# A mixture-of-experts stage cut into 48 tiles of 512 slots and nine of 256, in place of 56 tiles of 512

## The chip, the cores and the metric

The kernel runs on one core of one Trainium2 chip. The metric is the device time of one execution in microseconds (us), median of several runs. A core has a matrix engine (TensorE, PE in the profile, with its weight loads as PEld), VectorE (DVE), ScalarE (ACT), GpSimd (POOL), SyncE (SP, which here only issues transfers), and 16 DMA engines that they share. Each engine runs its own instruction stream in order, and the streams meet at semaphores.

## The reference, cut to what matters

The program pools patches of 64 images to 64 x 196 = 12,544 rows (tokens) of 192 numbers, applies a linear-attention block, and then a feed-forward layer in which each token goes to two of eight experts:

```python
def _L0_ffn_ref(x, Wg, W1, b1, W2, b2):
    gate_scores = jnp.einsum('bsd,de->bse', x, Wg)          # 8 experts
    topk_scores, topk_idx = jax.lax.top_k(gate_scores, 2)
    topk_probs = jax.nn.softmax(topk_scores, axis=-1)
    h = jax.nn.gelu(jnp.einsum('bsd,edh->bseh', x, W1) + b1, approximate=False)   # 192 -> 384
    y = jnp.einsum('bseh,eho->bseo', h, W2) + b2                                   # 384 -> 192
    y_sel = jnp.take_along_axis(y, topk_idx[..., None], axis=2)
    return jnp.sum(topk_probs[..., None] * y_sel, axis=2)
...
h = h + _L0_ffn_ref(_layernorm(h, axis=-1), ...)
```

All numbers are 32-bit floats. With T = 12,544 tokens there are 2T = 25,088 pairs of a token and an expert.

## The kernel before, in words

Pooling takes about the first 390 us, attention and the gate's scores run to about 990 us, the expert stage to 1514 us, and the sum of the two experts' rows with the store of the result is the rest. The change touches the expert stage alone, with the small tables that steer it.

**Slots.** GpSimd scatters each token's row (192 numbers and 8 more: mean and scale, two destinations, two probabilities, the first expert) to the DRAM tensor slots_d, once for each of its two experts. Every expert has a region of REG = T + 512 rows there, so its tokens lie in a row, in the order in which they came.

**Tiles.** The expert stage walks over tiles of ST = 512 slots of one expert. How many tokens an expert has is known only at run time, but the number of tiles is fixed: 56, enough for any distribution, since 2T + 8 x 511 slots hold every split. For tile n a table in SBUF, where, gives its first row in slots_d and its expert, and eno the expert's number for the comparison in the weights. Two tables fill it, both computed by VectorE in table(dve, k, part) with short dependent instructions on 8 numbers: the first (k = 0), before the stage, for the EARLY = 28 tiles that can be filled with the tokens gated by then; the second (k = 1), during tiles 8 and 9, for the other 28. A tile past its expert's tokens works on filler rows.

**One tile.** SP loads the tile's rows (load_x, 400 KB), W1 of the expert (load_w1, three transfers) and b1, W2, b2 (load_w2, three), each into one of two slots (s = n % 2). VectorE normalises the rows (centred, L1763, four instructions of 128 x 192). TensorE transposes them (turn, L1636 and L1638, eight). ScalarE and VectorE split the transposed rows and W1 each into a rounded high part and the remainder (ScalarE: highs, L1715 to L1718, and weight_high, L1725; VectorE: turned, L1771, and weight_low, L1787 and L1789). These halves, xtr and w1r, have only one buffer each, so they are made for tile n+1 only when the hidden matmuls of tile n have read theirs. TensorE's hidden is 3 x 5 matmuls of 512 columns (L1653 to L1657), ScalarE puts Gelu on each third (tile, L1705), TensorE's output is 12 matmuls (L1666; the trace has two records for each), VectorE adds b2 (results, L1800), ScalarE multiplies by the probability (weighted, L1698, four), and GpSimd scatters the 512 rows to y_d in four indirect DMAs (send, L1854).

**Order.** It is written out by hand. TensorE: hidden(n), turn(n+1), output(n). ScalarE: the three Gelus of n with weighted(n-1) behind the first, then highs(n+1), weight_high(n+1). VectorE: turned(n+1) (with four instructions on 128 x 4 numbers for destinations and probabilities, L1775 to L1782), weight_low(n+1), results(n), centred(n+2). SP: for each tile two values read from where, then load_x, load_w1, a wait for the results of tile n-2 (L1617), load_w2. GpSimd also scatters tokens to slots_d during the first 28 tiles. Most tiles are in loops over pairs; the first few and the last stand in straight-line code.

## Time and profile before

| | us |
|---|---|
| runs before, median of 3 | 1604.6 |
| lowest and highest | 1603.04, 1608.93 |
| the profiled execution, its whole time | 1603.72 |
| its span, first to last instruction | 1602.0 |
| PE busy in the span | 1155.7 (72%) |
| DVE busy | 1145.3 (71%) |
| ACT busy | 808.1 (50%) |
| POOL busy | 652.0 (41%) |

The profiled execution is 0.9 us under the median. Busy shares are means over stages with different limits, so the rows below look at the expert stage by itself: from the first hidden matmul at 1013.9 us to the first load of the last stage at 1514.4 us.

### The profile page before, as it was taken

The numbers are of one execution on the slowest core, as the hardware profiler recorded it, in microseconds if no ns is written. First come the engines' busy times: TensorE is split into PE (matmuls) and PEld (weight loads), VectorE is DVE, ScalarE is ACT, GpSimd is POOL, SyncE is SP. The second block draws the span as 40 slices with busy tenths as digits, with TensorE's granted clock in tenths as the row PEclk, the third lists the DMA queues.
The fourth block names the chain that finished last, engine by engine and source line by source line (L and its number), as shares of the span: only waits on it lengthen the run. The fifth ranks groups of instructions, "written<-read, shape, count | busy, mean of one in ns | idle before, by whom it ended". The sixth has DMA issues, their size and how long they took to land. (4 is left out here: it accounts for less than half of the span.)

```text
span 1602.0 us, 28090 instructions
## 1 busy us (share of the span) xinstructions
PE 1155.7 (72%) x7909; PEld 943.0 (59%) x7909; DVE 1145.3 (71%) x2540; ACT 808.1 (50%) x2225; POOL 652.0 (41%) x691
## 2 busy tenths in 40 slices
PE   0303243245789999999999996799999999999500
PEld 0203122133458777877778775688888888888400
DVE  5685988989766878778787884477565655656385
ACT  1433323343146666666666663466666666676300
POOL 6000000000123267777777776365676444444300
PEclk9999999999999999999999999799999999999855
DMA  9999999997000111111111111566777666666399
GB/s 379 426 425 381 401 404 422 370 425 272 3 1 2 53 64 40 41 39 39 42 39 41 38 41 41 153 200 190 239 230 210 188 189 179 188 175 184 121 345 334
DMA packets 150891, 302.45 MB, mean 189 GB/s; under 512 B 53105, under 2 KB 117027, under 8 KB 140067
## 3 DMA queue, kind: packets, MB, share of 16 engines
q1 hardware_dynamic: 100012, 244.46, 42.8%
q0 software_dynamic: 23280, 42.66, 8.0%
q10 hardware_dynamic: 27527, 14.48, 3.0%
q8 instruction: 31, 0.51, 0.1%
q14 instruction: 41, 0.34, 0.1%
HBM read 242.30 MB, written 58.88 MB: 188 GB/s over the span
## 5 line engine op out<-in xcount | busy, mean ns | idle before, releaser
L1854 POOL DMA_INDIRECT y_d<-work x224 | 217.4, 971 | 230.7 <-ACT work L1698 175.4
L1043 DVE TENSOR_REDUCE h<-h 128x14 f32<-128x3584 f32 x63 | 244.5, 3881 | 73.8 <-DMA h<-in_x_dram 73.8
L473 POOL DMA_INDIRECT slots_d<-h,work x256 | 251.8, 983 | 68.3 <-issue 64.5
L1666 PE MATMUL p_qt<-us,work 128*128 128x192 f32 x1344 | 231.8, 329 | 14.3 <-issue 14.3
L1666 PEld LDWEIGHTS p_qt<-us,work 128*128 128x128 f32 x1344 | 216.9, 190 | 27.8 <-issue 27.8
L848 ACT ACTIVATE h<-h 128x256 f32<-128x256 f32 x294 | 117.4, 400 | 228.9 <-DMA h<-in_x_dram 122.4
L780 POOL TENSOR_TENSOR work<-work 98x528 f32<-98x528 f32 x128 | 136.3, 1065 | 142.1 <-ACT work L950 77.6
L1771 DVE TENSOR_TENSOR xtr<-p_kd,xtr 128x512 fp32r<-128x512 f32 x112 | 71.7, 682 | 141.0 <-ACT xtr L1715 141.0
L1489 PE MATMUL p_qt<-kuw,work 128*98 128x104 f32 x1536 | 147.8, 253 | 1.2 <-ACT work L960 1.2
L1489 PEld LDWEIGHTS p_qt<-kuw,work 128*98 128x98 f32 x1536 | 145.7, 165 | 3.1 <-ACT kuw L933 1.3
L1705 ACT ACTIVATE work<-p_qk,work 128x512 f32<-128x512 f32 x56 | 38.6, 690 | 159.2 <-PE p_qk L1657 156.3
L960 ACT ACTIVATE work<-p_qt 88x392 f32<-88x392 f32 x192 | 90.4, 487 | 10.4 <-PE p_qt L1456 9.9
L945 ACT ACTIVATE work<-p_kd,kmx 98x528 f32<-98x528 f32 x128 | 90.0, 703 | 0.0
L1182 DVE TENSOR_REDUCE qm<-p_qd 98x12 f32<-98x528 f32 x128 | 89.3, 698 | 0.2 <-PE p_qd L1438 0.2
L747 POOL COPY work<-work 98x384 bf16<-98x384 bf16 (+1 forms) x5 | 3.7, 736 | 207.9 <-DVE work L1129 207.9
L1177 DVE TENSOR_REDUCE ss<-work 98x24 f32<-98x384 f32 x128 | 70.5, 550 | 24.1 <-ACT work L941 23.4
L1368 PE MATMUL p_qd<-w,us 128*112 128x264 bf16 x112 | 38.2, 445 | 67.4 <-DVE h L1143 67.4
L1698 ACT ACTIVATE work<-work 128x192 f32<-128x192 f32 x224 | 83.0, 445 | 5.3 <-DVE work L1800 5.3
L1763 DVE TENSOR_SCALAR work<-work 128x192 f32<-128x192 f32 x224 | 71.3, 382 | 16.5 <-DMA work<-slots_d 16.5
L979 ACT CAST us<-p_qd 36x196 f32 (+1 forms) x64 | 20.1, 314 | 119.6 <-PE p_qd L1509 119.6
L599 POOL DMA_DIRECT2D work<-pooled_d x4 | 2.7, 674 | 183.0 <-DMA pooled_d<-h 102.3
L1324 PE MATMUL p_qk<-h,work 12*98 12x12 f32 x192 | 33.9, 315 | 56.4 <-DMA work<-pooled_d 56.3
(289 smaller groups left out, 2847.9 us busy)
## 6 DMA issues: line engine op xcount, KB each, us to landing
h<-in_x_dram SPq DMA_DIRECT2D x84, 1792.0 KB, 13.1
work<-slots_d SPq DMA_DIRECT2D x56, 400.0 KB, 3.6
work<-y_d SPq DMA_DIRECT2D x64, 294.0 KB
us<-in_L_ffn_W_dram SPq DMA_DIRECT2D x56, 288.0 KB
us<-in_L_ffn_W_dram SPq DMA_DIRECT2D x56, 192.0 KB
us<-in_L_ffn_W_dram SPq DMA_DIRECT2D x112, 96.0 KB
out_dram<-h ACTq DMA_DIRECT2D x32, 294.0 KB
work<-in_L_ffn_b_dram SPq DMA_DIRECT2D x56, 96.0 KB
```

The costliest lines, as they stand in the source:

```text
L473: pool.indirect_dma_start(out=slots_d[:, :], out_offset=bass.IndirectOffsetOnAxis(ap=hbi[:, k, n:n + 1], axis=0), in_=h2v[:, n, :], in_off ...
L780: pool.tensor_tensor(e, e, d.unsqueeze(3).to_broadcast([HT, 2, NH // 2, M]), ALU.mult)\
L848: op = act.activation(part[:, j], part[:, j], ACT.Copy, accum_out=strips[:, r % RING, 3, j:j + 1])
L945: act.activation(ek[:, s, t, :, 0:HALF], p_kd[0:HT, :, 0:HALF], ACT.Exp, bias=kmx[0:HT, 2:3]).then_inc(ek_done, 1)
L960: act.activation(eqt[0:PM, s, 2 * r:2 * r + 2, :], p_qt[0:PM, r % 2, 0:2 * TOK].rearrange("p (a t) -> p a t", a=2), ACT.Exp).then_inc(eq_d ...
L1043: dve.tensor_reduce(strips[:, r % RING, s, :], xt[:, s, :].rearrange("p (k j l) -> p j k l", k=PATCH, l=PATCH), AX.XY, ALU.add).then_inc(p ...
L1182: dve.tensor_reduce(qm[:, s, t, :].rearrange("p (g h) -> p g h", g=2), p_qd[0:HT, :, 0:HALF].rearrange("p g (h m) -> p g h m", m=M), AX.X, ...
L1489: mm = pe.matmul(p_qt[0:HT, 1, col:col + WIN], eqt[:, s, p, HT * t:HT * t + HT], kuw[:, s, at0:at0 + WIN], start=(p == 0), stop=(p == PAIR ...
L1666: mm = pe.matmul(p_qt[:, q // 2, D * (q % 2):D * (q % 2) + D], hid[:, m, 128 * q:128 * q + 128], w2t[:, s, m, :], start=(m == 0), stop=(m ...
L1698: act.activation(ys[:, s, q, :], ys[:, s, q, :], ACT.Copy, scale=ypr[:, s, q, 1:2])\
L1771: dve.tensor_tensor(xtr[rows, 1, c, :], p_kd[rows, c, :], xtr[rows, 0, c, :].bitcast(F32), ALU.subtract).then_inc(xt_done, 1)
L1854: pool.indirect_dma_start(out=y_d[:, :], out_offset=bass.IndirectOffsetOnAxis(ap=ydst[:, s, q:q + 1], axis=0), in_=ys[:, s, q, :], in_offs ...
```

## The change

The number of tiles of 512 slots goes from 56 to 48, and SMALL = (2T + 8 x 255) // 256 - 96 = 9 tiles of SH = 256 slots stand behind them. 48 x 512 + 9 x 256 = 26,880 slots in place of 28,672. The second table now serves tiles 28 to 47: it gives an expert one more tile of 512 only if over 256 of its tokens are left. A third table gives what is left to the tiles of 256. The steps of the tables are regrouped (helpers counts, regions, shares), and the second and third are worked out during tiles 8 to 11 in place of 8 and 9; the work on VectorE in tile 8 grows by four short instructions.

A small tile does each step of a large one with half the slots: two normalising instructions, four transposes, the same 15 hidden matmuls with 256 columns, six output matmuls, Gelu on 128 x 256, one addition on 128 x 384, two weightings, two scatters. The weights of the expert are loaded and split whole, as for a large tile: 128 x 768 numbers on ScalarE and two instructions on VectorE. The small tiles stand in straight-line code behind the loops, and there the weights are split ahead of the rows.

```diff
+SH = ST // 2
+ETILES = 48
+SMALL = (2 * T + NE * (SH - 1)) // SH - 2 * ETILES
+TILES = ETILES + SMALL
+EARLY = 28
...
-        TABLED = (17, 38)
+        TABLED = (17, 42, 61)
...
+            unit = (ST, ST, SH)[k]
+            half = (unit - 1) / (2.0 * unit)
...
+                    counts(2, c[:, 1, :], (SH - 1.0) / ST - half)
+                    steps(7)
+                    regions(7, taken)
+                    shares(11, ETILES - EARLY, all_taken)
+                    steps(14)
+                    dve.tensor_tensor(all_taken, all_taken, taken, ALU.add).then_inc(tab_d, 1)
+                else:
+                    dve.scalar_tensor_tensor(out=c[:, 1, :], in0=all_taken, scalar=-float(ST), in1=cx[:, 1, 0, :], ...
+                    counts(1, c[:, 1, :], half)
+                    steps(6)
+                    regions(6, all_taken)
...
+        def blocks(n):
+            return SQ if not isinstance(n, int) or n < ETILES else SQ // 2
...
                 tiles(EARLY, ETILES)                                    # SP
+                sp.wait_ge(tab_d, TABLED[2])
+                for n in range(ETILES, TILES):
+                    row, e = place(n)
+                    sp.wait_ge(ypr_done, 2 * n - 2)
+                    load_x(row, n % 2, blocks(n))
+                    sp.wait_ge(w1_lo, 2 * n - 2)
+                    load_w1(e, n % 2)
+                    sp.wait_ge(ys_b, n - 1)
+                    load_w2(e, n % 2)
...
-                hidden(ETILES - 1)                                      # TensorE
-                output(ETILES - 1, ETILES // 2 - 1, 1)
+                for n in range(ETILES - 1, TILES):
+                    hidden(n)
+                    if n + 1 < TILES:
+                        turn(n + 1, (n + 1) // 2, (n + 1) % 2)
+                    output(n, n // 2, n % 2)
...
-                tile(ETILES - 1, ETILES // 2 - 1, 1)                    # ScalarE
-                weighted(ETILES - 1, 1)
+                for n in range(ETILES, TILES):
+                    tile(n - 1, (n - 1) // 2, 1 - n % 2)
+                    weight_high(n, n // 2, n % 2)
+                    highs(n)
+                tile(TILES - 1, (TILES - 1) // 2, (TILES - 1) % 2)
+                weighted(TILES - 1, (TILES - 1) % 2)
...
-                turned(ETILES - 1, 1)                                   # VectorE
-                weight_low(ETILES - 1, 1)
-                results(ETILES - 2, ETILES // 2 - 1, 0)
-                results(ETILES - 1, ETILES // 2 - 1, 1)
+                for n in range(ETILES - 2, TILES):
+                    if n + 1 < ETILES:
+                        turned(n + 1, (n + 1) % 2)
+                        weight_low(n + 1, (n + 1) % 2)
+                    elif n + 1 < TILES:
+                        weight_low(n + 1, (n + 1) % 2)
+                        turned(n + 1, (n + 1) % 2)
+                    results(n, n // 2, n % 2)
+                    if n + 2 < TILES:
+                        centred(n + 2, (n + 2) // 2, n % 2)
...
+                for n in range(ETILES, TILES):                          # GpSimd
+                    send(n, n % 2)
```

ScalarE, one tile before, inside the loop: from weighted on a tile to the split of the next tile's rows and W1 (us is the loaded W1, p_kd the transposed rows).

```order
L1698 ACTIVATE work<-work 128x192 x4
L1705 ACTIVATE work<-p_m,work 128x512
L1704 REGISTER_ALU
L1705 ACTIVATE work<-p_qd,work 128x512
L1712 REGISTER_ALU
L1714 REGISTER_ALU
L1715 CAST xtr<-p_kd 128x512
L1716 CAST xtr<-p_kd 64x512
L1717 REGISTER_ALU
L1718 CAST xtr<-xtr 64x512
L1725 CAST w1r<-us 128x768
```

ScalarE, one small tile after, in the same place of the cycle.

```order
L1758 ACTIVATE work<-p_qk,work 128x256
L1750 ACTIVATE work<-work 128x192 x2
L1758 ACTIVATE work<-p_m,work 128x256
L1758 ACTIVATE work<-p_qd,work 128x256
L1779 CAST w1r<-us 128x768
L1769 CAST xtr<-p_kd 128x256
L1770 CAST xtr<-p_kd 64x256
L1772 CAST xtr<-xtr 64x256
```

The instructions are the same in kind, all but the one on 128 x 768 are shorter, weighted is two in place of four, and the split of W1 has moved ahead of that of the rows.

VectorE, the last tile's preparation before, with the previous tile's result behind it (L1771 is turned, L1787 and L1789 weight_low, L1800 results).

```order
L1771 TENSOR_TENSOR xtr<-p_kd,xtr 128x512
L1771 TENSOR_TENSOR xtr<-p_kd,xtr 64x512
L1775 TENSOR_SCALAR work<-work 128x4
L1778 SCALAR_TENSOR_TENSOR work<-work 128x4
L1780 TENSOR_TENSOR work<-work 128x4
L1782 TENSOR_TENSOR work<-work 128x4
L1787 TENSOR_TENSOR w1r<-us,w1r 128x384
L1789 TENSOR_TENSOR w1r<-us,w1r 64x384
L1798 CAST work<-work 128x4
L1800 TENSOR_TENSOR work<-p_qt,work 128x768
```

VectorE, one small tile after, in the same place (L1847 and L1849 weight_low, L1831 turned, L1861 results, L1821 centred).

```order
L1847 TENSOR_TENSOR w1r<-us,w1r 128x384
L1849 TENSOR_TENSOR w1r<-us,w1r 64x384
L1831 TENSOR_TENSOR xtr<-p_kd,xtr 128x256
L1831 TENSOR_TENSOR xtr<-p_kd,xtr 64x256
L1835 TENSOR_SCALAR work<-work 128x2
L1838 SCALAR_TENSOR_TENSOR work<-work 128x2
L1840 TENSOR_TENSOR work<-work 128x2
L1842 TENSOR_TENSOR work<-work 128x2
L1859 CAST work<-work 128x2
L1861 TENSOR_TENSOR work<-p_qt,work 128x384
```

The two instructions on W1 keep their shape and have moved ahead of the two on the rows, which are half as wide.

## Rows read from the trace of the kernel before

**Rows 1.** Windows: us, busy (count) of PE PEld DVE ACT POOL, clock, DMA share, GB/s.

```profile
280.00:320.00 40.00, 10.70 (x34) 4.34 (x34) 36.69 (x23) 11.74 (x58) 0.61 (x1) 1.00 0.99 368
...
993.00:1005.00 12.00, 0.00 (x0) 0.00 (x0) 0.24 (x1) 0.00 (x0) 4.05 (x6) 0.55 0.19 54
...
1026.00:1426.00 400.00, 388.40 (x2160) 345.19 (x2159) 252.73 (x705) 263.54 (x509) 224.35 (x234) 1.00 0.67 200
```

**Rows 2.** Timeline of PE, one tile (start us, us, operation), and two later tile starts.

```profile
1304.28 0.49 PE L1653 MATMUL p_qk<-xtr,w1r 128*128 128x512 f32 x1
...
1305.30 0.39 PE L1657 MATMUL p_qk<-xtr,w1r 128*128 128x512 f32 x1
...
1307.81 0.60 PE L1636 MATMUL p_kd<-ident,work 128*128 128x128 f32 x4
...
1309.05 4.14 PE L1666 MATMUL p_qt<-us,work 128*128 128x192 f32 x24 [0.21 <-issue]
...
1425.88 0.49 PE L1653 MATMUL p_qk<-xtr,w1r 128*128 128x512 f32 x1
...
1495.37 0.53 PE L1653 MATMUL p_qk<-xtr,w1r 128*128 128x512 f32 x1
```

**Rows 3.** Timeline of ACT in the same tile.

```profile
1305.73 0.69 ACT L1705 ACTIVATE work<-p_qk,work 128x512 f32<-128x512 f32 x1 [2.87 <-PE p_qk L1657]
...
1306.32 1.48 ACT L1698 ACTIVATE work<-work 128x192 f32<-128x192 f32 x4
...
1307.71 0.67 ACT L1705 ACTIVATE work<-p_m,work 128x512 f32<-128x512 f32 x1
...
1308.28 0.68 ACT L1705 ACTIVATE work<-p_qd,work 128x512 f32<-128x512 f32 x1
...
1310.69 0.83 ACT L1725 CAST w1r<-us 128x768 fp32r<-128x768 f32 x1
```

**Rows 4.** Timeline of DVE in the same tile.

```profile
1309.58 1.28 DVE L1771 TENSOR_TENSOR xtr<-p_kd,xtr 128x512 fp32r<-128x512 f32 x2 [2.65 <-ACT xtr L1715]
...
1311.56 0.56 DVE L1787 TENSOR_TENSOR w1r<-us,w1r 128x384 fp32r<-128x384 f32 x1
...
1312.14 0.56 DVE L1789 TENSOR_TENSOR w1r<-us,w1r 64x384 fp32r<-64x384 f32 x1
...
1313.31 0.95 DVE L1800 TENSOR_TENSOR work<-p_qt,work 128x768 f32<-128x768 f32 x1
```

**Rows 5.** Timeline of SP, first tiles, and of ACT behind it.

```profile
1001.64 0.36 SPq L1582 DMA_DIRECT2D work<-slots_d  x1
...
1004.12 0.45 SPq L1592 DMA_DIRECT2D work<-in_L_ffn_b_dram  x1
...
1006.33 0.83 ACT L1725 CAST w1r<-us 128x768 fp32r<-128x768 f32 x1 [15.87 <-DMA us<-in_L_ffn_W_dram]
...
1006.95 0.35 SPq L1582 DMA_DIRECT2D work<-slots_d  x1
```

**Rows 6.** Waits of SP, 1290 to 1480 us: us in total, times, longest.

```profile
SPq L1617 <- DVE work L1800: 62.0, 22, 3.0
```

**Rows 7.** Timeline of PE in the first tile, at the lower clock.

```profile
1006.06 1.12 PE L1636 MATMUL p_kd<-ident,work 128*128 128x128 f32 x4 [16.13 <-DVE work L1763]
```

**Rows 8.** Timeline of the last tile: PE, POOL, SP.

```profile
1500.23 4.14 PE L1666 MATMUL p_qt<-us,work 128*128 128x192 f32 x24 [1.14 <-issue]
...
1506.74 0.97 POOL L1854 DMA_INDIRECT y_d<-work  x1 [3.24 <-ACT work L1698]
...
1510.55 0.96 POOL L1854 DMA_INDIRECT y_d<-work  x1 [0.30 <-issue]
...
1514.38 0.80 SPq L1886 DMA_DIRECT2D work<-y_d  x2
```

**Rows 9.** Timeline of DVE behind the second table's first part.

```profile
1099.35 0.17 DVE L523 SCALAR_TENSOR_TENSOR work<-work 128x8 f32<-128x8 f32 x1
...
1100.78 1.28 DVE L1771 TENSOR_TENSOR xtr<-p_kd,xtr 128x512 fp32r<-128x512 f32 x2 [1.26 <-ACT xtr L1715]
```

More of the change, by code:

```diff
@@ L490, in table, with shares @@
+            def shares(at, most, to):
+                dve.tensor_scalar(c[:, 7, :], c[:, 4, :], float(most), None, ALU.min).then_inc(tab_d, 1)
+                steps(at + 1)
+                dve.tensor_tensor(to[:, 1:NE], c[:, 7, 1:NE], c[:, 7, 0:NE - 1], ALU.subtract).then_inc(tab_d, 1)
+                dve.tensor_copy(to[:, 0:1], c[:, 7, 0:1]).then_inc(tab_d, 1)
             if part == 0:
-                dve.tensor_tensor(c[:, 0, :], seen[:, :], tabf[:, NE:2 * NE], ALU.subtract).then_inc(tab_d, 1)
@@ L508, in table @@
+                    counts(1, c[:, 0, :], -half)
+                    steps(6)
+                    shares(6, EARLY, taken)
+                elif k == 1:
+                    dve.tensor_tensor(c[:, 0, :], seen[:, :], tabf[:, NE:2 * NE], ALU.subtract).then_inc(tab_d, 1)
+                    steps(1)
                     dve.scalar_tensor_tensor(out=c[:, 1, :], in0=taken, scalar=-float(ST), in1=c[:, 0, :],
                                              op0=ALU.mult, op1=ALU.add).then_inc(tab_d, 1)
-                    steps(2)
@@ L540, in table @@
+                dve.tensor_scalar(where[:, TILES + first:TILES + last], tj[0:1, 0, 0:n], NE - 1.0, None,
                                   ALU.min).then_inc(tab_d, 1)
-                dve.tensor_scalar(eno[:, at], tj[:, 0], -1.0, float(NE), ALU.mult, ALU.add).then_inc(tab_d, 1)
+                dve.tensor_scalar(eno[:, at], tj[:, 0, 0:n], -1.0, float(NE), ALU.mult, ALU.add).then_inc(tab_d, 1)
                 steps(p + 6)
@@ L1630, in turn @@
                 def turn(n, i, s, first=False):
-                    pe.wait_ge(xn_done, SQ * n + SQ)
+                    nq = blocks(n)
+                    pe.wait_ge(xn_done, before(n) + nq)
                     if not first:
                         pe.wait_ge(xt_done, 2 * n)
-                    for q in range(SQ):
+                    for q in range(nq):
                         pe.transpose(p_kd[:, 0, 128 * q:128 * q + 128], xin[:, s, q, 0:128], ident[:, :])
-                    for q in range(SQ):
+                    for q in range(nq):
                         mm = pe.transpose(p_kd[0:DB, 1, 128 * q:128 * q + 128], xin[:, s, q, 128:D], ident[:, :])
@@ L1663, in output @@
                         pe.wait_ge(ys_b, n)
-                    for q in range(SQ):
+                    for q in range(blocks(n)):
                         for m in range(3):
@@ L1696, in weighted @@
                     act.wait_ge(ys_b, n + 1)
-                    for q in range(SQ):
+                    for q in range(blocks(n)):
                         act.activation(ys[:, s, q, :], ys[:, s, q, :], ACT.Copy, scale=ypr[:, s, q, 1:2])\
@@ L1761, in centred @@
                     dve.wait_ge(x_ld[s], 16 * i + 16)
-                    for q in range(SQ):
+                    for q in range(blocks(n)):
                         dve.tensor_scalar(xin[:, s, q, 0:D], xin[:, s, q, 0:D], xin[:, s, q, W_MEAN:W_MEAN + 1],
@@ L1767, in turned @@
                     dve.wait_ge(xt_ps, n + 1)
+                    nq = blocks(n)
+                    w = 128 * nq
                     for c in range(2):
@@ L1821, in step @@
                     centred(n + 2, i + 1, s)
-                for n in range(2, 10):
+                for n in range(2, 12):
                     step(n, n // 2, n % 2)
@@ L1850, in send @@
                     pool.wait_ge(ydst_done, n + 1)
-                    for q in range(SQ):
-                        pool.wait_ge(ys_done, SQ * n + q + 1)
+                    for q in range(blocks(n)):
+                        pool.wait_ge(ys_done, before(n) + q + 1)
                         pool.sem_inc(sent, 1)
@@ L1873, in _ @@
                         send(2 * i + s, s)
-                for s in range(2):
-                    pool.wait_ge(ys_out[s], 64 * (ETILES // 2))
+                for n in range(ETILES, TILES):
+                    send(n, n % 2)
+                for n in range(TILES, TILES + 2):
+                    pool.wait_ge(ys_out[n % 2], landed(n, n // 2))
         y_v = y_d[0:2 * T, :].rearrange("(b p m) n -> b p (m n)", p=HT, m=4)
```

166 lines of the change are left out of this document (84 added, 82 removed).

## The prediction

> **What bounds the kernel now.** I read three views in this order: the busy time by windows, to find the engine that is full in the expert stage; the timeline of one tile on each engine, for durations and for who starts late; and the waits of SP, for the slack of the queue that loads the weights. The windows say that TensorE is busy 388.4 of 400 us between 1026 and 1426 us, at the full clock, with VectorE and ScalarE at about 65% [rows 1]. In the timeline the hidden matmuls of a tile begin at 1304.28 and those of tile 47 at 1425.88, 14 tiles later: 8.69 us a tile, and eight more end at 1495.37, 69.5 us later [rows 2]. TensorE has one hole in it, between the end of the transposes and the output matmuls. So 56 tiles cost 56 periods, and the price of a tile is TensorE's.
>
> **What goes.** H(n) is the start of the hidden matmuls of tile n. Before, H(47) to H(55) is 69.5 us, and from H(55) to the first load of the last stage 1514.38 - 1495.37 = 19.0 us [rows 2, 8]. Nothing up to H(47) gets shorter. So the question is how long nine small steps take in place of eight large ones, and how long the last tile takes to drain.
>
> **TensorE in a small tile.** A hidden matmul of 512 columns starts every 0.23 us: (1305.30 - 1304.28) over four, less 0.1 for the first [rows 2]. With 256 columns I take half, 0.12, and 15 of them and the first one's 0.1 make 1.9. The trace has no such matmul of 256 columns; the bounds are 0.11, which is what a transpose of 128 columns with a load of the same size shows (1307.81, four in 0.6 with the pipeline's 0.27 at the end), and 0.23, no gain at all [rows 2]. Transposes and the hole, 1307.81 to 1309.05, lose 0.44 of 1.24. Output is half of 3.9 (1309.05 to the next tile's start at 1304.28 + 8.69 = 1312.97), that is 1.95. TensorE needs 1.9 + 0.8 + 1.95 = 4.65 us for a small tile. If it stayed the bound, nine steps would take 42 us, but it does not.
>
> **The chain that takes its place.** xtr and w1r have one buffer each, so the split for tile n+1 starts only behind the hidden matmuls of tile n, and on ScalarE behind its Gelus. In a small tile, from H(n):
> - First Gelu: 1305.73 - 1304.28 = 1.45 before, less five half matmuls and a shorter last one: 0.90 [rows 2, 3].
> - Gelu, from one to the next: 1306.32 - 1305.73 = 0.59. The instruction on 768 columns takes 0.83 and one weighting of 192 columns 0.35, so 256 columns are worth 0.48 x 256 / 576 = 0.2: 0.39 [rows 3].
> - weighted: four in 1307.71 - 1306.32 = 1.39, two in 0.69 [rows 3].
> - The second Gelu, 1308.28 - 1307.71 = 0.57 before, 0.37 now, and the third the same [rows 3].
> - The split of W1 keeps its size: 0.83 on ScalarE [rows 3], 0.03 to VectorE, and 1311.56 to 1312.70 = 1.14 there [rows 4]. The three casts of the rows on ScalarE lie beside this 1.14.
> - turned: two in 1.28; VectorE's 384 columns less (0.56 beside 0.95) are 0.39, so 256 less are 0.27, twice: 0.74 [rows 4], and 0.1 to TensorE.
>
> The sum is 0.90 + 0.39 + 0.69 + 0.74 + 0.83 + 0.03 + 1.14 + 0.74 + 0.10 = 5.56 us. The bounds: if every instruction scaled fully with its columns, about 5.2; if the half instructions cost what whole ones do, 0.6 more for the Gelus, 0.5 for the first matmuls, 0.54 for turned: 7.2. I take 5.56, since each size lies between two that the rows show. Weighted is not late: VectorE finishes the result 0.70 (1310.86 to 1311.56) + 0.55 behind turned, at H(n) + 1.15, and ScalarE reaches it at 1.29 [rows 4].
>
> **SP and the weights.** Two steps of this kernel hang on SP's queue: the result of tile n-2 (at H(n-1) + 1.15) lets SP issue b1 of tile n; from that issue to the rows of tile n+1 it is 1006.95 - 1004.12 = 2.83 us in straight code, and from the issue of a tile's rows to ScalarE's work on its W1 1006.33 - 1001.64 = 4.69 [rows 5]. With 0.2 for the wake-up and 2.84 from that work to H(n+1), two periods cannot be shorter than 1.15 + 0.2 + 2.83 + 4.69 + 2.84 = 11.7, so one is not under 5.86. The rows are half as many now: 200 KB less at the 368 GB/s of a full DMA stretch [rows 1] is 0.5 us, and the bound falls to 5.6. The two chains meet, so I take 5.8 for a small period. Before, SP waited 62.0 / 22 = 2.8 us a tile for results [rows 6], so none of this showed.
>
> **The sum.** H(47) to H(48): a full tile less 0.44 of transposes, 8.25. H(48) to H(49): ScalarE still has four weightings of the large tile 47, from 1.29 to 2.68, then 0.74 + 0.83 + 0.03 + 1.14 + 0.74 + 0.1: 6.3. Seven periods of 5.8: 40.6. Together 55.2 (rounded up) against 69.5, a gain of 14.3. The end: from H(56) the third Gelu ends at 2.85, output starts at 2.95 and takes 4.14 - 2.0 [rows 8], to 5.1; to the first send it was 1506.74 - 1504.37 = 2.37, now 0.4 less for the smaller result, to 7.1; the first send to the load of the last stage was 7.64, less two sends of 1.27 (a third of 1510.55 - 1506.74) 5.1, so 12.2 against 19.0: a gain of 6.8 [rows 8]. In all 21.1 us from the profiled execution's 1603.7: 1582.6. Its time lies 0.9 under the median of the runs, so I say 1583.
>
> **Costed at nothing.** The four more short instructions in tile 8 (0.17 and a wait each, 0.8) go into the 1.26 us for which VectorE waited there; if that cover were gone, they cost their 0.8 once [rows 9]. The third table falls in tiles 10 and 11, which had no such work. The wait of SP for it stands ahead of tile 48's loads, some 300 us after it is met. GpSimd has two sends of 1.27 in a period of 5.8.
>
> **Rivals.**
> - *The queue and the DMA engines take over.* W1 arrives later than in the first tile, because it queues behind W2, b2 and the scatters. With 1.3 us more landing a period is (11.7 + 1.3) / 2 = 6.5: 7 x 0.7 = 4.9 more, 1587.5; with twice that, 1592. For it: the bound of 5.86 is above the first chain. Against it: a small tile moves 200 + 384 + 97 + 288 + 197 KB = 1.17 MB (the rows, W1, b2, W2, y), 201 GB/s at 5.8 us, just what the DMA engines carried up to 1426 us at a share of 0.67 [rows 1].
> - *The matmuls don't get shorter*, because each weight load must be waited for. The third Gelu then waits for the fifteenth matmul, ends near 4.1 in place of 2.8, and a period is 6.9: with 1.3 more in the last tile 1592. Against it: the transposes with the same load [rows 2].
> - *The clock falls, and the kernel is slower.* With two thirds of its work gone from each period TensorE pauses between groups. At half clock (1.2 GHz of 2.4) a small tile costs TensorE what a large one costs now: in the first tile four transposes took 1.12, not 0.60 [rows 7]. Hidden 3.5, the third Gelu to 4.3, output to 8.3: 8.25 + 8.7 + 7 x 8.3 = 75, and 15.9 for the end: 2.5 us slower than before, 1606. It decides from a period of 8.0, and with the clock as it is from 8.8 (21.1 / 7 over 5.8). Against it: between 280 and 320 us TensorE was busy 10.7 of 40 us and the clock stayed full; it fell between 993 and 1005 us, where TensorE did nothing at all [rows 1]. The forecast has pauses of about 1 us.
>
> The Trainium skill ("TensorE: Matmul & The Clock Gate", section "HAM oscillation — how this bites in real kernels") speaks against this change: short groups of matmuls with waits between them may run each group at the half clock, and thin tiles are better padded to 512. By that rule the sum is the 1606 of the last rival; by the windows above it is 1583. I give the windows more weight.
>
> **How the numbers follow.** Forecast 0.64, with its own range 1578 to 1587; queue and DMA 0.17; matmuls 0.07; clock 0.05; 0.07 for what I have not named, such as stalls of the straight-line code. The range 1577 to 1594 takes in the first three. Half a per cent, 8 us, is about what a measurement tells from no change; faster than that are the first three cases: 0.88; within it, most of the clock's case and of the unnamed 0.08; slower 0.04.
>
> **What would show it.** The hidden matmuls' starts: 6.3 after tile 48, then 5.6 to 5.9 apart, and TensorE waiting for VectorE's turned ahead of each. The first to fail would be the cover of W1: ScalarE idle before its split of W1 with a DMA named would mean the queue; a pitch over 0.13 in the 256-column matmuls the second rival; a granted clock under 1.00 between H(48) and H(56) the third. A start of tile 47 other than 1425.9 would make the zeros wrong.

## The result and the profile after

| | before | changed |
|---|---|---|
| median, us | 1605.6 | 1595.9 |
| lowest and highest | 1603.04, 1608.93 | 1591.99, 1598.46 |
| runs | 5 | 5 |
| profiled execution, its span | 1603.72, 1602.0 | 1591.99, 1590.2 |

The ratio is 0.9936, 95% interval 0.9921 to 0.9952: 9.7 us faster, where the forecast said 21 and its range ended at 1594. The direction was right and less than half of the size came. The profiled execution is the fastest of the five, 3.9 us under their median, where the kernel before's is 1.9 under its own: what follows from its trace accounts for 1591.99 and not for 1595.9.

The windows of the changed kernel (us, then busy time and count of PE, PEld, DVE, ACT, POOL, granted clock, DMA share, GB/s):

```profile
1026.00:1426.00 400.00, 388.36 (x2161) 345.23 (x2160) 255.85 (x728) 262.91 (x508) 224.31 (x234) 1.00 0.67 200
1434.00:1482.00 48.00, 37.86 (x249) 33.14 (x247) 28.65 (x92) 29.65 (x74) 18.25 (x18) 1.00 0.69 191
1483.00:1503.00 20.00, 3.57 (x24) 3.10 (x22) 1.06 (x3) 2.69 (x7) 3.83 (x4) 0.74 0.06 20
```

The large tiles are as they were [rows 1]. In the small tiles TensorE is busy 79% of the time, and the clock stayed at 1.00. The third window holds the end of the last tile and behind it a hole: over 10 us with nothing in it, on any engine.

PE of the changed kernel (start us, us, operation, idle time before it): the end of tile 47, the start of 48, and one small tile.

```profile
1425.13 0.53 PE L1702 MATMUL p_qk<-xtr,w1r 128*128 128x512 f32 x1
...
1430.00 4.14 PE L1715 MATMUL p_qt<-us,work 128*128 128x192 f32 x24 [0.68 <-issue]
1433.84 0.42 PE L1702 MATMUL p_qk<-xtr,w1r 128*128 128x256 f32 x1
...
1440.23 0.36 PE L1702 MATMUL p_qk<-xtr,w1r 128*128 128x256 f32 x1 [0.49 <-issue]
1440.42 0.28 PE L1703 MATMUL p_qk<-xtr,w1r 128*128 128x256 f32 x1
1440.54 0.28 PE L1704 MATMUL p_qk<-xtr,w1r 128*128 128x256 f32 x1
...
1443.14 2.19 PE L1715 MATMUL p_qt<-us,work 128*128 128x192 f32 x12 [0.46 <-issue]
1445.94 0.36 PE L1702 MATMUL p_qk<-xtr,w1r 128*128 128x256 f32 x1 [0.61 <-issue]
...
1448.94 0.44 PE L1684 MATMUL p_kd<-ident,work 128*128 128x128 f32 x2 [0.98 <-DVE work L1821]
...
1452.41 0.36 PE L1702 MATMUL p_qk<-xtr,w1r 128*128 128x256 f32 x1 [0.86 <-DVE xtr L1831]
```

H(47), the start of the hidden matmuls of tile 47, is 1425.13. The steps from one H to the next (from unrounded times) are 8.70, 6.39, and then 5.71, 6.47, 5.60, 6.93, 5.59, 5.96, 5.87 (mean 6.02). The 256-column matmuls are 0.12 apart. The waits of ACT, DVE and SP between 1433 and 1482 us (us in total, times, longest) say what the longer steps waited for:

```profile
ACT w1r L1779 <- DMA us<-in_L_ffn_W_dram: 2.2, 3, 1.2
```

```profile
DVE work L1821 <- DMA work<-slots_d: 3.1, 5, 1.2
```

```profile
SPq L1630 <- DVE work L1861: 8.3, 7, 3.6
```

These answer to [rows 6]: SP still waits for results, but W1 and the rows now land late in some tiles. ACT's timeline has one at 1449.52, in the 6.47 us step (L1779 is weight_high; its duration is that of [rows 3]):

```profile
1443.05 0.83 ACT L1779 CAST w1r<-us 128x768 fp32r<-128x768 f32 x1
...
1449.52 0.83 ACT L1779 CAST w1r<-us 128x768 fp32r<-128x768 f32 x1 [0.77 <-DMA us<-in_L_ffn_W_dram]
```

**The hole at the end.** H(56) is 1482.36. POOL's last sends, and SP's first load of the last stage (compare [rows 8]):

```profile
1489.43 0.96 POOL L1921 DMA_INDIRECT y_d<-work  x1 [2.30 <-ACT work L1750]
1490.70 0.96 POOL L1921 DMA_INDIRECT y_d<-work  x1 [0.30 <-issue]
```

```profile
1502.56 1.67 SPq L1955 DMA_DIRECT2D work<-y_d  x4
```

From the end of the last send, 1491.66, to that load it is 10.9 us; before it was 2.9 (1510.55 + 0.96 to 1514.38). What stands in between is shown by neither the busy times nor the waits. It shows when one asks for the line of the block whose end lies there, L1609 (`with nc.Block() as block:` of the expert stage), and for the records of the engines' sequencers (name, count, shortest/median/longest in ns, first and last start in us):

```profile
L1609 SPq DRAIN  x1: 128/128/128, 1479.2 to 1479.2; - x1
L1609 PEldq DRAIN  x1: 2065/2065/2065, 1485.4 to 1485.4; - x1
L1609 DVEq DRAIN  x1: 666/666/666, 1487.5 to 1487.5; - x1
L1609 ACTq DRAIN  x1: 827/827/827, 1488.2 to 1488.2; - x1
...
L1609 POOLq DRAIN  x1: 9045/9045/9045, 1493.3 to 1493.3; - x1
```

Of the kernel before, the same line (L1571 there):

```profile
L1571 POOLq DRAIN  x1: 1042/1042/1042, 1513.1 to 1513.1; - x1
```

### The profile page after: what moved, and what is told of

Its sections match the earlier page's. It is cut to its first block and busy times, and to the rows that moved or that the text cites. A ratio compares the mean times of both kernels' runs of the same rounds, so it can differ in the third digit from the quotient of the medians.

```text
span 1590.2 us, 27638 instructions
## 1 busy us (share of the span) xinstructions
PE 1130.2 (71%) x7812; PEld 920.4 (58%) x7812; DVE 1139.3 (72%) x2559; ACT 794.1 (50%) x2218; POOL 639.5 (40%) x677
## 5 line engine op out<-in xcount | busy, mean ns | idle before, releaser
L1921 POOL DMA_INDIRECT y_d<-work x210 | 205.0, 976 | 223.1 <-ACT work L1750 174.5
L1715 PE MATMUL p_qt<-us,work 128*128 128x192 f32 x1260 | 218.2, 329 | 15.5 <-issue 15.4
L1715 PEld LDWEIGHTS p_qt<-us,work 128*128 128x128 f32 x1260 | 203.2, 190 | 28.5 <-issue 28.5
L818 POOL TENSOR_TENSOR work<-work 98x528 f32<-98x528 f32 x128 | 136.3, 1065 | 141.7 <-ACT work L988 77.3
L1831 DVE TENSOR_TENSOR xtr<-p_kd,xtr 128x512 fp32r<-128x512 f32 (+1 forms) x114 | 68.2, 640 | 116.1 <-ACT xtr L1769 115.9
L1758 ACT ACTIVATE work<-p_qk,work 128x512 f32<-128x512 f32 (+1 forms) x57 | 37.4, 656 | 155.5 <-PE p_qk L1706 155.5
L1821 DVE TENSOR_SCALAR work<-work 128x192 f32<-128x192 f32 x210 | 67.3, 382 | 18.5 <-DMA work<-slots_d 18.4
L1750 ACT ACTIVATE work<-work 128x192 f32<-128x192 f32 x210 | 78.3, 445 | 3.0 <-DVE work L1861 3.0
```

The lines of the kernel that those rows point to most:

```text
L818: pool.tensor_tensor(e, e, d.unsqueeze(3).to_broadcast([HT, 2, NH // 2, M]), ALU.mult)\
L1715: mm = pe.matmul(p_qt[:, q // 2, D * (q % 2):D * (q % 2) + D], hid[:, m, 128 * q:128 * q + 128], w2t[:, s, m, :], start=(m == 0), stop=(m ...
L1750: act.activation(ys[:, s, q, :], ys[:, s, q, :], ACT.Copy, scale=ypr[:, s, q, 1:2])\
L1921: pool.indirect_dma_start(out=y_d[:, :], out_offset=bass.IndirectOffsetOnAxis(ap=ydst[:, s, q:q + 1], axis=0), in_=ys[:, s, q, :], in_offs ...
```

## The experiments

Two questions: what sets the length of that DRAIN, and what makes a small step 6.02 and not 5.6 or 5.8. Theory A: it depends on how many indirect scatters GpSimd has issued; B and C put it down to the code or the place of the last sends. Theory E came later, from the runs: GpSimd owes some work for each indirect scatter, and pays for it either on the way, where it may be hidden, or in a DRAIN. Each was run beside the kernel before, whose median was 1604.0 us beside experiments 1, 2, 3 and 9, 1606.2 beside 4 and 10, 1606.6 beside 5, 6, 8 and 11, and 1605.3 beside 7 and 12. Kernels from different groups are better compared by their ratios to it.

### 1. More scatters behind the small tiles (sends480)

The changed kernel with 14 more scatters, two behind the sends of each of the tiles 48 to 54, into a tensor of their own: 480 in the whole program, as many as the kernel before has.

```diff
+                        if at < 14:
+                            if at >= 2:
+                                pool.wait_ge(xs_out[q], 16 * (at // 2))
+                            pool.indirect_dma_start(
+                                out=(y_x0, y_x1)[q][:, :], ... in_=fill[:, 0, 0, 0:D], ...).then_inc(xs_out[q], 16)
```

> The changed kernel with 14 more indirect scatters on GpSimd (of a constant tile into a scratch tensor, one behind each scatter of small tiles 48 to 54), so that the whole program has 480 of them, as the kernel before had, in place of 466. All 14 are in straight-line code and end 12 us before the last scatter. In the changed kernel the stage ends late: GpSimd's DRAIN at the end of the block takes 9.05 us (1.04 before), and SP's first load of the last stage waits for it. Theory A (the DRAIN pays for the scatters since the last full group of 32: 480 is one past a group, 466 is 19 past one): DRAIN near 1.0 us, the time 8 us under the changed kernel's, 1587 to 1588, profiled span near 1582. Theory B (it pays 0.5 us for each scatter issued in straight-line code behind the last loop: 18 there, none before): 32 of them, DRAIN near 16 us, 7 us slower than the changed kernel. Theory C (the place of the block's end in the code, which must be fetched): DRAIN stays near 9 us, time unchanged.

Measured: 1586.1 us (1584.32 to 1587.5), ratio 0.9885 (0.9869 to 0.9902). From the last send's end to the first load it is 3.1 us (1493.97 to 1497.05), with this DRAIN:

```profile
L1612 POOLq DRAIN  x1: 1205/1205/1205, 1495.6 to 1495.6; - x1
```

A kernel that issues more near the end is faster than the changed one, by 10 us in the medians and 8 by the ratios (0.9885 and 0.9936), and its DRAIN is 7.8 us shorter. Theories B (16 us) and C (9 us) do not fit.

### 2. More scatters in the kernel before (before509)

```diff
+                        if q == 0 and (not isinstance(n, int) or n == EARLY - 1):
...
+                            pool.indirect_dma_start(
+                                out=y_x0[:, :], ... in_=fill[:, 0, 0, 0:D], ...).then_inc(xs_out[0], 16)
```

> The kernel before with 29 more indirect scatters on GpSimd (a constant tile into a scratch tensor), one in tile 27 and one in each of the 28 tiles of the loop, where GpSimd has over 3 us of slack a tile: 509 in all, 30 past a full group of 32. Theory A (groups of 32): the DRAIN at the end of the expert stage grows from 1.04 us to about 14 us (8.0 us for 18 scatters more gave 0.45 each), and the time with it to 1617. Theory B (scatters in straight-line code) and theory C (place of the code): DRAIN stays near 1 us, time 1604 to 1606.

Measured: one run, 1609.7 us, and a DRAIN of 3.74 us:

```profile
L1574 POOLq DRAIN  x1: 3737/3737/3737, 1515.4 to 1515.4; - x1
```

Longer than 1.04, as a count demands, but far from the number that A expected. That form of A is wrong.

### 3. The small sends in a loop (sendloop)

```diff
-                for n in range(ETILES, TILES):
-                    send(n, n % 2)
+                with pool.Fori(ETILES // 2, TILES // 2) as i:
+                    for s in range(2):
+                        send_small(pool, 2 * i + s, s, sent)
+                send(TILES - 1, (TILES - 1) % 2)
```

> The changed kernel with GpSimd's scatters of small tiles 48 to 55 in a loop over pairs, tile 56 behind it in straight-line code; their number is the same (466). Theory A (groups of 32): DRAIN stays at 9 us, time as the changed kernel's, 1592 to 1598. Theory B (0.5 us for each scatter in straight-line code behind the last loop, 2 here): DRAIN 1 to 2 us, 8 us faster. Theory C (place of the code): DRAIN changes in either direction, by what can't be said.

Measured: one run, 1597.2 us, and the DRAIN to the nanosecond as in the changed kernel:

```profile
L1618 POOLq DRAIN  x1: 9045/9045/9045, 1496.8 to 1496.8; - x1
```

The code around the sends does not matter; B and C fall.

### 4. The DRAIN by itself (drains)

All of the reference's work is left out. 29 blocks stand one behind the other, each with a given number of indirect scatters (128 rows of 192 numbers), each scatter landed before the block ends.

```python
COUNTS = (1, 2, 3, 4, 6, 8, 10, 12, 14, 15, 16, 17, 18, 20, 24, 28, 30, 31, 32, 33, 34, 48, 16, 18, 0, 1, 31, 9, 9)
for count in COUNTS:
    with nc.Block() as block:
        ... count times: wait for the landing of the one before the last, pool.indirect_dma_start(...)
        ... wait for all
```

> Only the disputed cost, the rest of the computation is left out: 29 blocks one after the other, in each GpSimd issues some indirect scatters of 128 rows x 192 numbers, waits for the last two to land, and the block ends with its DRAIN. Counts 1, 2, 3, 4, 6, 8, 10, 12, 14, 15, 16, 17, 18, 20, 24, 28, 30, 31, 32, 33, 34, 48, 16, 18, 0, 1, 31, 9, 9. Theory A as first put (the DRAIN pays 0.45 us for each scatter past a full group of 32) has lost its slope, since 509 scatters gave 3.7 us where it said 14. Theory A2: the DRAIN depends on the number of scatters since the last block's end (256 in the changed kernel, 270 with 14 more, 299 in the third), most at a full multiple of 16 (9 us) and falling by about 0.5 us for each one over, so 16, 32, 48 show some 9 us and 14, 30 about 1. Theory A3: it depends on the number since the start of the program (466, 480, 509), with the same law, so blocks of the same count (16 and 16, 18 and 18, 9 and 9) differ. Theory D: it is the time that GpSimd needs behind its last scatter for something else (no dependence on counts): all DRAINs alike.

Blocks of 1, 16, 48, again 16, and 0 scatters:

```profile
L122 POOLq DRAIN  x1: 131/131/131, 8.0 to 8.0; - x1
...
L122 POOLq DRAIN  x1: 1348/1348/1348, 152.4 to 152.4; - x1
...
L122 POOLq DRAIN  x1: 3957/3957/3957, 606.0 to 606.0; - x1
...
L122 POOLq DRAIN  x1: 1348/1348/1348, 632.7 to 632.7; - x1
...
L122 POOLq DRAIN  x1: 46/46/46, 661.4 to 661.4; - x1
```

The DRAIN takes 0.05 us + 0.0815 us for each scatter since the DRAIN before: (3957 - 1348) / 32 = 81.5 ns, (1348 - 131) / 15 = 81.1. It does not matter that nothing was in flight, nor how many scatters the program had issued in all: 16 cost 1348 ns after 75 others and after 406. This is theory E's price. The law was measured up to 48, and 3.96 us. A2 wanted some 9 us at 16, 32 and 48, A3 different times for equal counts, D the same time for all: none of them fits. The program has 490 scatters in all, and none of its pauses inside a block is over 0.37 us, at the 128th, 328th and 470th neither.

### 5. Four more scatters (sends470)

The edit of the first experiment with 4 in place of 14.

> The changed kernel with 4 more indirect scatters on GpSimd (a constant tile into a scratch tensor, behind the scatters of small tiles 48 and 49), 470 in all. The microbenchmark gave a DRAIN of 0.05 us + 0.08 us for each scatter since the last DRAIN. By that the changed kernel's 9.05 us are 110 scatters not yet cleaned up behind, of 256 in the stage, the kernel before's 1.04 are 12 of 270, and those with 480 and 509 scatters 14 and 45. In all three longer programs GpSimd stands still for 2.1 to 2.7 us more than its neighbours' 0.3 ahead of scatter 470 of the program. Theory E (GpSimd cleans up behind its scatters when its ring is full, which is at scatter 470, or else at the DRAIN, 0.08 us for each): with 470 the full ring comes just in time, DRAIN under 0.6 us and the time 8 to 9 us under the changed kernel's. Theory A2 (a count modulo 16 or 32): 260 in the stage is 4 past a multiple of 16 and 32: DRAIN about 7 us.

Measured: one run, 1590.1 us, and a DRAIN of 1.37 us. The end shrinks to 3.3 us (1495.41 to 1498.66), as E has it in direction; its number, under 0.6, was too low. The second form of A, which wanted 7 us, is wrong. So between 466 scatters and 470 the debt falls from that of 110, (9.05 - 0.05) / 0.0815, to that of 16. POOL's timeline shows where the rest went. In the kernel before, the pauses between two sends of one tile with nothing between them are 0.3 us, but for the two of the first and third row:

```profile
1206.34 0.96 POOL L1854 DMA_INDIRECT y_d<-work  x1 [2.01 <-issue]
...
1490.06 0.96 POOL L1854 DMA_INDIRECT y_d<-work  x1 [3.96 <-ACT work L1698]
1493.41 0.96 POOL L1854 DMA_INDIRECT y_d<-work  x1 [2.39 <-issue]
1494.67 0.96 POOL L1854 DMA_INDIRECT y_d<-work  x1 [0.31 <-issue]
```

Counted from the program's start, the scatters behind these two are the 328th and the 470th. The first pause is in every kernel at the same number. (A third, of 1.6 us, stands ahead of the 128th, in the attention part. It is in every kernel but the two that have DRAINs there, experiments 8 and 11, where it is 0.3 us: a DRAIN ahead of a pause takes it away.) The second is ahead of the 470th in all four kernels that have one and no DRAIN in the stage: 2.39 us before, 2.18 in the first experiment, 2.01 here, and 5.25 in the second experiment, where the usual pause at that place of a tile is 2.65. In sends480 it is this row:

```profile
1478.72 0.96 POOL L1931 DMA_INDIRECT y_x<-us,work  x1 [2.18 <-issue]
```

The changed kernel ends with its 466th scatter. It stops four short of the pause in which the others pay.

### 6. A DRAIN ahead of each tile's sends (drainstage)

```diff
                 def send(n, s):
+                    if not isinstance(n, int) or n >= EARLY:
+                        pool.drain()
                     pool.wait_ge(ydst_done, n + 1)
```

> The changed kernel with a DRAIN instruction on GpSimd ahead of the sends of each tile from tile 28 on, where GpSimd waits 3 to 4 us a tile anyway; no scatter is added. Theory E (0.08 us for each scatter since the last clean-up): each of these DRAINs costs 0.4 us of GpSimd's slack, the one at the end of the block falls from 9.05 to 0.3 us, the time is 8.5 to 9 us under the changed kernel's, 1587. Rival F (the DRAIN also waits for every transfer in flight, on any queue, or holds up the other engines): the extra ones cost 2 us and more each; that still fits the slack of GpSimd, but the scatters go late and VectorE waits for them; time no better than the changed kernel's.

Measured: 1588.1 us (1585.52 to 1589.63), ratio 0.9901 (0.9875 to 0.9927). The DRAINs in the stage take 3.4 to 8.4 us, since each also waits for the sends still queued ahead of it, and they lie in GpSimd's slack; the one at the block's end is nearly free, and the load of the last stage follows the last send by 2.1 us.

```profile
L1918 POOLq DRAIN  x29: 3366/5174/8415, 1265.3 to 1486.7; - x29
```

```profile
L1609 POOLq DRAIN  x1: 212/212/212, 1495.3 to 1495.3; - x1
```

No work of the computation was added or taken away, only the place of payment. This is the direct test of the cause. The gain is 7.8 us by the medians and 5.6 by the ratios, whose intervals just touch (0.9927 and 0.9921); of the times themselves none overlap (1585.5 to 1589.6, and 1592.0 to 1598.5). Rival F was right that a DRAIN here costs over 2 us, and wrong that the time would not be better.

### 7. One DRAIN only (onedrain)

```diff
+                    if isinstance(n, int) and n == ETILES:
+                        pool.drain()
```

> The changed kernel with one DRAIN on GpSimd ahead of the first send of tile 48, and none elsewhere in the stage. Theory E (GpSimd owes about 0.08 us for each indirect scatter since it last cleaned up, and pays where a DRAIN stands): the DRAIN at tile 48 pays for the 92 scatters of the 110 that were owed, 7.5 us or more with the sends still queued, the one at the block's end for the 18 small sends, 0.05 + 0.0815 x 18 = 1.52 us; the sends of tiles 48 and 49 run late by some 5 us, and that is caught up before the end. Last send to first load 3.5 us in place of 10.9, whole 1588 to 1590. Rival (it is the number of DRAINs in the stage, or that they stand in the second half's every tile, that made the earlier gain): the DRAIN at the end stays above 5 us and the time at 1594 to 1596. Rival H (the late sends hold ScalarE's weightings and so the matmuls): the end's DRAIN is 1.5 but periods behind tile 49 grow by 3 us or more together, 1592.

Measured: 1588.6 us (1587.9 to 1590.14), ratio 0.99 (0.9884 to 0.9917). POOL's timeline around the one DRAIN, which starts while the last two sends of tile 47 are still queued, and the two DRAINs by their lines:

```profile
1441.22 0.96 POOL L1923 DMA_INDIRECT y_d<-work  x1 [0.30 <-issue]
1452.10 0.96 POOL L1923 DMA_INDIRECT y_d<-work  x1 [9.92 <-issue]
```

```profile
L1918 POOLq DRAIN  x1: 12173/12173/12173, 1439.1 to 1439.1; - x1
```

```profile
L1609 POOLq DRAIN  x1: 1527/1527/1527, 1496.2 to 1496.2; - x1
```

The first ends at 1451.2, 9.1 us behind the last queued send's end at 1442.2; at the block's end 18 scatters cost 1.53, and the law of experiment 4 gives 1.52. The last send to the first load is 3.4 us. The rival with the number of DRAINs falls. Rival H is half right: the late sends held VectorE once for 2.9 us (`results`' destinations, waiting for the scatter of y), the steps behind tile 51 were 8.72 and 6.90, and H(49) to H(56) is 44.3 us in place of 42.1 (42.1 to 43.9 in the other kernels with SP's order unchanged); that did not undo the gain.

Those 9.1 us are more than the debt behind the 448th scatter, since a DRAIN with sends still queued ahead of it also waits for something behind the last of them. Experiment 6 shows how long, with 4 scatters since the DRAIN before, which cost 0.38 by the law:

```profile
1414.77 0.96 POOL L1923 DMA_INDIRECT y_d<-work  x1 [0.30 <-issue]
```

```profile
L1918 POOLq DRAIN  x1: 5548/5548/5548, 1412.7 to 1412.7; - x1
```

It ends at 1418.2, 2.5 us behind the end of the send. Over the 28 DRAINs there that have 2 or 4 scatters to pay for, it is 1.5 to 2.8 us (once 4.2), so 1.2 to 2.5 more than the law (once 4.0). If this comes on top of the debt, as an estimate 6.6 to 7.9 us of the 9.1 are debt, and the expected price of 92 scatters, 7.5, lies in that. The price from the 448th scatter to the 466th then grows by 1.2 to 2.5 us, and 18 scatters cost 1.5 by the law.

### 8. DRAINs in the attention part too (drainall)

The kernel of experiment 6 with a DRAIN ahead of each image's first scatter to slots_d:

```diff
                     rows = rows_of(b)
+                    if rows:
+                        pool.drain()
```

> As drainstage, and also a DRAIN ahead of the first scatter of each image in the attention stage. There the block ends with a DRAIN of 15.9 us in every kernel so far, 7.3 us of it behind the last scatter at 992 us, in which no engine works. Theory E: those 7.3 us fall to 1 to 2, so another 5.5 to 6 us less than drainstage, 1581. Rival G (the 7.3 us there are the landing of the last scatters and not their clean-up, or GpSimd has no slack in the attention stage and each DRAIN of 0.2 us delays the image): no gain beyond drainstage, or a loss of 0.2 us for each of 60 images.

Measured: 1612.9 us (1608.86 to 1619.06), ratio 1.0049 (1.0032 to 1.0066), slower. The DRAIN at the attention block's end falls from 15.9 us to 6.5, and ends 1.7 us behind the last scatter in place of 7.3, as theory E had it. But each of the 51 on the way lasts 1.5 us as a rule, and there GpSimd has no slack, since its multiplications (L818) are in the attention's chain:

```profile
L856 POOLq DRAIN  x51: 383/1506/7495, 568.2 to 1009.0; - x51
```

Most of the 1.5 us is a multiplication that is still queued when the DRAIN starts. This one starts at 628.63, and the DRAIN around it (628.58, 1.50 us) ends 0.4 us behind it:

```profile
628.63 1.06 POOL L818 TENSOR_TENSOR work<-work 98x528 f32<-98x528 f32 x1 [1.57 <-ACT work L990]
```

The first hidden matmul comes at 1039.4, some 25 us later. Rival G was right in kind, with 0.2 us for each of 60 images too low: paying early helps only where the engine has time.

### 9. SP's order turned (w1first)

The rows and W1 of tile n+1 ahead of the wait and of b1 and W2 of tile n, in the changed kernel:

```diff
+                e = rows_and_w1(ETILES)
                 for n in range(ETILES, TILES):
+                    e_next = rows_and_w1(n + 1) if n + 1 < TILES else None
                     sp.wait_ge(ys_b, n - 1)
                     load_w2(e, n % 2)
+                    e = e_next
```

> The changed kernel with SP's order for the small tiles turned: rows and W1 of tile n+1 are issued ahead of b1, W2, b2 of tile n, so that W1 no longer queues behind the wait for the result of tile n-2. Theory W (the periods over 5.6 us, up to 6.93, are W1 or the rows landing late): all periods of the small tiles fall to 5.56 to 5.75 us, ScalarE no longer waits for the W1 transfer, H(56) - H(49) falls from 42.1 to 39.5 us: 2 to 3 us faster than the changed kernel, with the DRAIN at 9 us as before. Rival (the weights' path only moves: W2 and b1 become late in W1's place): ScalarE waits ahead of the first Gelu, periods stay at a mean of 6.0 and the time does not change.

Measured: 1595.2 us (1593.17 to 1595.82), ratio 0.9942 (0.9925 to 0.9958), as the changed kernel. No wait for W1 is left on ScalarE, and this one has come (between 1433 and 1490 us):

```profile
ACT work L1763 <- DMA work<-in_L_ffn_b_dram: 13.2, 4, 4.6
```

The steps behind tile 49 are 5.61, 7.64, 6.14, 5.78, 8.54, 6.15, 6.26, their mean 6.59. The lateness moved from W1 to b1, and in this profile it grew; the profiled execution, 1595.82, is 3.8 us above the changed kernel's, while the medians are alike.

### 10. The table's values read early (placeearly)

```diff
-                    row, e = place(n)
                     sp.wait_ge(ypr_done, 2 * n - 2)
                     load_x(row, n % 2, blocks(n))
                     sp.wait_ge(w1_lo, 2 * n - 2)
                     load_w1(e, n % 2)
+                    row, e_next = place(n + 1) if n + 1 < TILES else (None, None)
                     sp.wait_ge(ys_b, n - 1)
                     load_w2(e, n % 2)
```

> The changed kernel with one edit on SP: the two values of tile n+1 are read from the table ahead of SP's wait for the result of tile n-2 and the loads of W2 for tile n, in place of behind them. SP's way from the issue of b1 of tile n to the rows of tile n+1 falls from 2.83 us to about 1.6. Theory W2 (the late W1 is SP's round of table reads and six issues, and turning its order only moved the lateness to b1 and W2): the bound of two periods falls from 11.7 to 10.5 us, the periods from 6.0 in the mean to 5.6 to 5.7, H(56) - H(49) from 42.1 to 39.5: 2.5 us faster than the changed kernel, DRAIN at 9.05 as before. Rival (W1 is late because the DMA engines are full): ScalarE still waits for it, periods stay near 6.0.

Measured: 1592.4 us (1591.83 to 1598.31, five runs), ratio 0.9926 (0.9902 to 0.995); its interval and the changed kernel's overlap. H(49) to H(56) is 42.2 us, where 39.5 was expected and the changed kernel has 42.1. So the time between SP's wait and its issues is not all that makes the steps long. What ScalarE waited for in the longest one, 7.18 us, was the landing of b1, issued 5.9 us before its use (1461.04 and 1466.95):

```profile
ACT work L1760 <- DMA work<-in_L_ffn_b_dram: 4.7, 2, 2.6
```

### 11. Experiments 8 and 10 together (combined)

> drainall and placeearly together, the version that should beat both kernels. The gains are at different places (end of two blocks; SP's round in the small tiles, where placeearly gave periods of 6.03 in the mean against 6.02 to 6.2 in kernels without it, so at most 1 us): 1580 to 1581, 23 us under the kernel before. If they share something (SP's loads of the last stage), no more than drainall.

Measured: 1611.0 us (1606.51 to 1623.9), ratio 1.0046 (1.0021 to 1.0071). The attention's loss stays. H(49) to H(56) is 40.6 us, a mean of 5.80, the shortest of all. One profile shows that, so it is a sign that 5.8 can be had, not a proof of how.

### 12. The best of them (final)

Experiments 6 and 10 together.

> The changed kernel with a DRAIN ahead of the sends of each tile from 28 on, and with SP reading the table's values of the next small tile ahead of its wait. Theory: the two are independent. The end as with the DRAINs alone (0.2 us of DRAIN, last send to first load about 2.1), 1588.1; the early reading was worth between 0 and 3 us of periods, so 1585 to 1588 and a mean small period of 5.8 to 6.0. Rival (lateness only moves among the loads and the early reading is worth nothing): 1588 +- 1.5 and periods of 6.0 to 6.1.

Measured: **1584.9 us** (1582.02 to 1586.1), ratio 0.9869 (0.9852 to 0.9887). It beats both kernels, by 20 and by 11 us. The load of the last stage follows the last send by 2.1 us, and H(49) to H(56) is 41.3 us, 5.91 a step. Experiment 6 alone has 43.7 there and 0.9901 (0.9875 to 0.9927); the intervals overlap a little, so the early reading is probably worth something beside the DRAINs. The profiles point the same way: the three kernels with it have 40.6, 41.3 and 42.2 us from H(49) to H(56), and the six without it 42.1 to 43.9 (w1first and onedrain, whose small tiles run differently, left out). That is one profile of each, and no more is shown.

## Why the prediction was wrong

**The step that failed** is the sum's last term: "the first send to the load of the last stage was 7.64, less two sends of 1.27 ... 5.1, so 12.2 against 19.0". The first send was right: forecast H(56) + 7.1 = 1489.5, measured 1489.43. From there it was 13.1 us, not 5.1. I carried 7.64 over as if it were transfers and waits that keep their size. But 1.04 of it was a DRAIN whose length depends on how GpSimd's scatters stand at the end of the block, and it became 9.05: 8.0 us of gain gone. Experiments 4, 6 and 7 show the mechanism (a price for each scatter, which can be paid elsewhere), 6 with nothing else changed. None of the rivals named it, and the 0.07 for what I had not named was about stalls of straight-line code.

**What had been there to see.** 7.64 us for four sends at 1.27 left 2.6 us unexplained, and I did not ask what they were. The records of the block's line would have told 1.04 of them, and the line of the attention block in the same trace has a DRAIN of 15.9 us: its size was plainly not constant.

```profile
L607 POOLq DRAIN  x1: 15872/15872/15872, 983.5 to 983.5; - x1
```

**The other steps.**
- *H(47) unchanged*: right, 1425.13 against 1425.88. The edits costed at nothing cost nothing.
- *H(47) to H(48), 8.25*: 8.70. I took 0.44 off for the missing transposes, but output of tile 47 waits for the third Gelu, which is as wide as ever. In [rows 2, 3] it could be read: the third Gelu ends at 1308.96, and output starts at 1309.05.
- *H(48) to H(49), 6.3*: 6.39.
- *The chain of 5.56*: 5.59 or 5.60 in the undisturbed steps of each kernel. Its pieces came out as taken, as the matmuls' 0.12, and in the steps of ACT and DVE.
- *Seven steps of 5.8*: 6.02, 1.5 us more in all. The first rival, the queue and the DMA engines, was right in kind: W1 is late in three tiles and the rows in five, by 1.2 us at most. Its 6.5 did not come, but 6.02 is at the lucky end: in the profiles of sends480, sendloop, sends470 and drainstage, where the small tiles are loaded and computed by the same code, the mean is 6.12 to 6.26.
- *The matmuls that don't shorten* and *the clock that falls*: neither came. TensorE's pauses between 1434 and 1482 us are 1.7 us at most and the granted clock is 1.00, its level of 2.4 GHz. The rule of the Trainium skill ("TensorE: Matmul & The Clock Gate", section "HAM oscillation — how this bites in real kernels") that I had weighed against the windows did not bite here.

The account of the profiled execution: 1582.6 forecast, - 0.75 for H(47), + 2.0 for the steps (0.45, 0.1 and 1.5), + 8.0 for the end, is 1591.9; measured 1591.99. The forecast for the median was 1583 and the median is 1595.9, so some 3.5 us of the miss lie in the other executions, of which there is no trace.

**Open.** What of the debt is paid on the way, and what fixes the pauses. Counted from the last pause (the 470th or the 328th scatter counted in), the DRAIN at the stage's end stands so:

| kernel | scatters so far | since the pause | DRAIN, us | by 0.05 + 0.0815 n |
|---|---|---|---|---|
| sends470 | 470 | 1 | 1.37 | 0.13 |
| before | 480 | 11 | 1.04 | 0.95 |
| sends480 | 480 | 11 | 1.20 | 0.95 |
| before509 | 509 | 40 | 3.74 | 3.31 |
| drainstage, at tile 28 | 368 | 41 | 2.5 to 3.8 | 3.39 |
| onedrain, at tile 48 | 448 | 121 | 6.6 to 7.9 | 9.9 |
| changed | 466 | 139 | 9.05 | 11.4 |

The ranges are estimates. The first DRAIN of drainstage ends 5.0 us behind the last queued send's end, that of onedrain 9.1, and from both the 1.2 to 2.5 of experiment 7 is taken off. The rows from 11 to 41 are near the law, so the count starts anew at a pause. The first row is not, nor are the last two: a pause seems to leave some work behind, and both of the last fall short of the law by 2 to 3 us, in the last row the price of 29 scatters, as if these had been paid on the way. I did not test where, nor why the pause lies ahead of the 470th, nor why 2.1 us there stand for what a DRAIN pays with 8. In a small tile, which loads land late varies from kernel to kernel, and no edit that I tried gives back with certainty the 0.2 to 0.7 us between the chain's 5.6 and the mean steps.

## What to carry to other kernels

Where a change removes the last tiles before a block's end, look at the sequencers' DRAINs there, in the records of the block's own line, and not only at busy times and waits: a time between two stages that no engine fills is a term to be explained before it is carried over. If GpSimd has issued indirect scatters, give it a DRAIN earlier, where it has slack, and not where it works in the critical chain: in this kernel that was worth 6 to 8 us of 1596 in the one place, and cost 25 us in the other. And when two chains of nearly the same length meet, forecast the period above the longer one: here 6.0 to 6.3, with a floor of 5.6 in the trace.

## What the runs showed of the hardware that was not expected

- GpSimd's DRAIN takes 0.05 us + 0.0815 us for each indirect scatter since the last DRAIN, with nothing in flight (experiment 4: 0.046 us for none, 3.957 for 48). With sends still queued ahead of it, it ended 1.2 to 2.5 us later than that behind the last of them, once 4.0 (experiment 6).
- In the kernels it was between 0.21 and 9.05 us at the end of the expert stage, 15.9 at the attention block's end (where it starts while scatters are queued, and goes on 7.3 us behind the last), while those of the other engines at the expert stage's end, in the kernels before and changed, were at most 3.1 us and were over before GpSimd's began.
- GpSimd pauses for 2 us ahead of the 328th scatter in every kernel, and ahead of the 470th where it comes to it without a DRAIN in the stage (2.0 to 2.4 us, and once 5.3 where 2.7 is usual). Ahead of the 128th it pauses for 1.6 us, or for 0.3 where DRAINs stand ahead of it.
- Fourteen more scatters of 128 rows near the end made the program 8 to 10 us faster (1586.1 against 1595.9, ratios 0.9885 and 0.9936).
